# Joining the adjacency's load with the first graph network: casting transfers, bf16 turns inside the attention

**Trace summary.** How to read it: one execution, slowest core, us unless ns; L and a number is a source line. 1 busy time by engine, 2 the same in 40 slices (tenths; PEclk the granted TensorE clock), 3 DMA queues, 4 the chain that set the end, 5 groups by cost and what they waited for, 6 DMA issues and landing times. The chain is left out here.

```text
span 1483.8 us, 23637 instructions
## 1 busy us (share of the span) xinstructions
PE 1218.5 (82%) x7839; PEld 949.6 (64%) x7839; DVE 1092.2 (74%) x1855; ACT 932.2 (63%) x1146; POOL 467.3 (31%) x528
## 2 busy tenths in 40 slices
PE   5999997389999993559999995489983399999991
PEld 5799996279999993424343442323332199999991
DVE  6557778668898895616759897456788579889884
ACT  4555565246666662289999972599931166666662
POOL 1030000234544543103321522225332234554444
PEclk9999998689999997679999997789995699999996
DMA  9500000457777773203333330158831457777755
GB/s 324 216 1 1 2 1 11 151 172 236 248 250 233 239 215 128 77 29 145 149 132 141 142 144 26 57 202 284 294 127 37 159 182 249 229 254 246 238 167 177
DMA packets 114601, 234.21 MB, mean 158 GB/s; under 512 B 15193, under 2 KB 86257, under 8 KB 104049
## 3 DMA queue, kind: packets, MB, share of 16 engines
q1 hardware_dynamic: 104816, 208.51, 41.5%
q0 software_dynamic: 8832, 24.13, 5.0%
q10 hardware_dynamic: 896, 0.86, 0.3%
HBM read 179.40 MB, written 54.07 MB: 157 GB/s over the span
## 5 line engine op out<-in xcount | busy, mean ns | idle before, releaser
L1101 ACT ACTIVATE hid_x<-ps_hx,b_sb 128x256 f32<-128x256 f32 x368 | 154.6, 473 | 176.8 <-PE ps_hx L963 176.8
L961 PE MATMUL ps_hx<-rows_hi_x,w_hi_x 128*128 128x256 f32 x736 | 205.4, 279 | 2.8 <-DVE rows_lo_x L1126 2.8
L961 PE MATMUL ps_yx<-w_hi_x,hid_hi_x 128*128 128x256 f32 x736 | 207.6, 282 | 0.0
L1476 POOL COPY near<-xn 128x64 f32<-128x64 f32 (+1 forms) x128 | 113.3, 891 | 296.8 <-PE ps_att_enc L1506 168.4
L963 PE MATMUL ps_hx<-rows_hi_x,w_lo_x 128*128 128x256 f32 x736 | 204.9, 278 | 0.0
L962 PE MATMUL ps_hx<-rows_lo_x,w_hi_x 128*128 128x256 f32 x736 | 204.9, 278 | 0.0
L962 PE MATMUL ps_yx<-w_lo_x,hid_hi_x 128*128 128x256 f32 x736 | 203.8, 277 | 0.0
L963 PE MATMUL ps_yx<-w_hi_x,hid_lo_x 128*128 128x256 f32 x736 | 203.7, 277 | 0.0
L1576 DVE TENSOR_TENSOR edge<-edge,adjT 128x2048 f32<-128x2048 f32 x64 | 147.3, 2321 | 56.2 <-ACT edge L1444 56.1
L1438 ACT ACTIVATE edge<-f,f_half 128x2048 f32 x96 | 185.9, 1987 | 0.0
L1444 ACT ACTIVATE edge<-edge 128x4096 f32<-128x4096 f32 x48 | 172.5, 3601 | 0.0
(11 more groups left out here) (286 smaller groups left out, 2768.1 us busy)
## 6 DMA issues: line engine op xcount, KB each, us to landing
kept_dram<-x SPq DMA_DIRECT2D x32, 1024.0 KB, 3.9
x<-kept_dram SPq DMA_DIRECT2D x32, 1024.0 KB, 4.9
xn<-in_L_ffn_w SPq DMA_DIRECT2D x23, 1024.0 KB, 5.8
xnT<-in_L_ffn_w SPq DMA_DIRECT2D x23, 1024.0 KB, 7.2
xn<-in_L_ffn_W SPq DMA_DIRECT2D x23, 1024.0 KB, 5.5
xnT<-in_L_ffn_W SPq DMA_DIRECT2D x23, 1024.0 KB, 7.2
adj_rows<-in_adj SPq DMA_DIRECT2D x16, 1024.0 KB, 5.1
got_c<-results SPq DMA_DIRECT2D x16, 512.0 KB, 7.3
```

The costliest lines, as they stand in the source:

```text
L961: nc.tensor.matmul(out, w_hi, x_hi, start=start, stop=False)
L1101: nc.scalar.activation(hid[:, m, :], ps_h[:, m, :], ACT.Relu, bias=b1_sb[:, u, m:m + 1]).then_inc(hid_full, 1)
L1476: nc.gpsimd.tensor_copy(g.near[:, j % g.NEAR, 0:DH], k.xn[:, j, ds((hp * 2 + q) * DH, DH)]).then_inc(near_ready, 1)
```

**Timings so far.**

- median of 3 runs: 1490.66 us
- profiled execution: its own time: 1485.55 us
- profiled execution: span of its records: 1483.8 us
- mean granted TensorE clock: 0.911
- PE (matmul) busy: 1218.5 us (82%)
- DVE (VectorE) busy: 1092.2 us (74%)
- ACT (ScalarE) busy: 932.2 us (63%)
- POOL (GpSimd) busy: 467.3 us (31%)
- last transfer of an adjacency row block issued: 56 us
- first convolution starts: 86.71 us
- attention's last product read by VectorE: 246.41 us

**Reference program.**

```python
def _L0_gnn_ref(x, adj_a, adj_b, W_sa, a_sa, W_gcnb, b_gcnb, Wa, ba, Wb, bb):
    type_sum_a = adj_a @ x
    type_sum_b = adj_b @ x
    attn_a = sigmoid(concatenate([type_sum_a, x], axis=1) @ Wa.T + ba)
    attn_b = sigmoid(concatenate([type_sum_b, x], axis=1) @ Wb.T + bb)
    h = x @ W_sa
    s_left, s_right = h @ a_sa[0, :Hd], h @ a_sa[0, Hd:]
    scores = s_left[:, None] + s_right[None, :]
    e = where(adj_a != 0, exp(-leaky_relu(scores, 0.01)), 0.0)
    attn = e / (sum(e, axis=1, keepdims=True) + 1e-05)
    x_a = attn @ h
    x_b = adj_b @ (x @ W_gcnb) + b_gcnb
    return sigmoid(attn_a * x_a + attn_b * x_b)

x = x + _L0_gnn_ref(_layernorm(x), adj, adj, ...)
x = x + _L0_ffn_ref(_layernorm(x), ...)      # 8 experts, 2 of them per token
x = x + _L1_gnn_ref(_layernorm(x), adj, adj, ...)
x = x + _L1_ffn_ref(_layernorm(x), ...)      # 8 experts, 2 of them per token
```

**Patch.** The two blocks become one. The adjacency's row blocks come in by transfers of the GpSimd queue that cast f32 to bf16, into three buffers of half the size. TensorE turns them in bf16 (`turn`, eight squares to a PSUM bank). Only row blocks 0 to 2 are turned before the first convolution; block 4q+3 is turned behind the first convolution of quarter q, and the three first ones of quarter q+1 in half blocks behind steps of quarter q's attention. ScalarE and VectorE each carry half of a turned block straight from PSUM into `mask` (three buffers in place of two, `mask_out`), so that the casts from `adjT` to `mask` fall away, and GpSimd casts `mask` to the bytes of `adjT` (`one_byte`), for which the first `cut` of each quarter waits. `s_left` is built from `small` by multiplying a broadcast column with the identity, behind the values. The convolution has two PSUM banks in place of four. The `b1` vectors are loaded by the sync queue and turned later; the first vector loads come ahead of the weights. The diff, cut to its core:

```diff
@@ -121,50 +121,75 @@
...
-def phase_load(k, I):
+def phase_gnn0(k, I):
...
-    RING = 4
-    GR = NT // 4
...
-    EARLY = 2
-    LEFT_AT = [5, 8, 11, 14]
-    by_act = lambda i, g: i < EARLY or g % 2 == 0
...
+    Q = 4
+    QT = NT // Q
+    QW = QT * P
+    W = CONV_W
+    XR = 4
+    ROWS = 3
+    MASKS = 3
+    RAW, RING = 4, 3
+    HT = NT // 2
+    TURN_AT = {2: (0, 0), 4: (0, 1), 6: (1, 0), 8: (1, 1), 10: (2, 0), 12: (2, 1)}
+    ACT_AT, DVE_AT = {4: 0, 8: 1, 12: 2}, {6: 0, 10: 1, 14: 2}
...
-                        sp.wait_ge(adj_ps, (i - RING + 1) * GR)
-                    sp.dma_start(adj_rows[:, i % RING, :], I["adj"][i * P:(i + 1) * P, :]).then_inc(adj_in[i % RING], 16)
+                sp.dma_start(b1_rows[:, 0, :], I["L0_ffn_b1"].rearrange("e (m p) -> (e m) p", p=P)).then_inc(b1_in, 16)
+                sp.dma_start(b1_rows[:, 1, :], I["L1_ffn_b1"].rearrange("e (m p) -> (e m) p", p=P)).then_inc(b1_in, 16)
...
+
+                def row_in(i):
+                    pool.dma_start(adj_b[:, i % ROWS, :], I["adj"][i * P:(i + 1) * P, :]).then_inc(adj_in[i % ROWS], 16)
+
+                def one_byte(i):
+
+                    pool.wait_ge(mask_act, i + 1)
+                    pool.wait_ge(mask_dve, i + 1)
+                    g.tensor_copy(k.adjT[:, :, i * P:(i + 1) * P], mask[:, i % MASKS].bitcast(F32)).then_inc(byte_ready, 1)
+                    if i + ROWS < NT:
+                        pool.wait_ge(turn_ps, 2 * i + 2)
+                        row_in(i + ROWS)
+
...
+                pool.wait_ge(consts, 3)
+                g.tensor_copy(ident_b[:], k.ident[:]).then_inc(consts, 1)
                 pool.wait_ge(vec_sb, 1)
...
-                pool.wait_ge(scored, 2 * KC)
-                for c in range(KC):
-                    g.tensor_scalar(left_w[:, c, :], k.ones[:], vec6[:, c, 5:6], None, ALU.mult).then_inc(left_ready, 1)
-                pool.wait_ge(consts, 10)
+                pool.wait_ge(x_in[1], 16)
+                for i in range(ROWS):
+                    row_in(i)
+                g.iota(iota_i[:], pattern=[[1, P]], base=0, channel_multiplier=0).then_inc(consts, 1)
+                g.iota(lane_i[:], pattern=[[1, 1]], base=1, channel_multiplier=1).then_inc(consts, 1)
+                g.iota(spare_i[:], pattern=[[P, ST]], base=TOP * N + 1, channel_multiplier=1).then_inc(consts, 1)
+                g.memset(k.below[:], float(BLK)).then_inc(consts, 1)
...
+                for i in range(MASKS):
+                    one_byte(i)
+                pool.wait_ge(tile_ready, NT)
+                for n in range(NT):
+                    g.tensor_scalar(k.x[:, n, :], k.x[:, n, :], 0.5, None, ALU.add).then_inc(half_up, 1)
+                for i in range(MASKS, NT):
+                    one_byte(i)
...
-                def turn(i):
-                    pe.wait_ge(adj_in[i % RING], 16 * (i // RING + 1))
-                    for g in range(GR):
-                        if i:
-                            pe.wait_ge(adj_sb_act if by_act(i - 1, g) else adj_sb_dve, evacuated(i - 1, g))
-                        for j in range(4):
-                            ins = t.transpose(ps_adj[:, g, j * P:(j + 1) * P],
-                                              adj_rows[:, i % RING, (4 * g + j) * P:(4 * g + j + 1) * P], k.ident[:])
-                        ins.then_inc(adj_ps, 1)
+                def turn(i, s):
+
+                    if s == 0:
+                        pe.wait_ge(adj_in[i % ROWS], 16 * (i // ROWS + 1))
+                    if i:
+                        pe.wait_ge(mask_dve if s else mask_act, i)
+                    for j in range(HT):
+                        ins = t.transpose(ps_turn[:, s, j * P:(j + 1) * P], adj_b[:, i % ROWS, (s * HT + j) * P:(s * HT + j + 1) * P], ident_b[:])
+                    ins.then_inc(turn_ps, 1)
...
-                    elif n == 1:
-                        pe.wait_ge(b1_sb, 2)
-                    else:
-                        pe.wait_ge(proj_sb, n - 1)
+                    elif n >= 4:
+                        pe.wait_ge(proj_sb, n - 3)
...
+                def values(n):
+                    if n < 4:
+                        pe.wait_ge(proj_sb, NT - 3 + n)
+                    else:
+                        pe.wait_ge(h_sb, n - 3)
+                    for c in range(KC):
+                        ins = t.matmul(proj(n)[:, 0:D], k.xnT[:, c, n * P:(n + 1) * P], k.w_sa[:, c, :],
+                                       start=(c == 0), stop=(c == KC - 1))
+                    ins.then_inc(h_ps, 1)
+
                 def left(q):
-                    pe.wait_ge(left_ready, KC)
-                    pe.wait_ge(pair_sb, NT // 2)
-                    if q >= 2:
+
+                    if q == 0:
+                        pe.wait_ge(proj_sb, NT)
+                        pe.wait_ge(b1_sb, 2)
+                    elif q >= 2:
                         pe.wait_ge(left_sb, q - 1)
-                    for c in range(KC):
-                        ins = t.matmul(ps_x[:, q % 2, :], left_w[:, c, :], k.xnT[:, c, q * 512:(q + 1) * 512],
-                                       start=(c == 0), stop=(c == KC - 1))
+                    for u in range(4):
+                        ins = t.matmul(ps_x(q)[:, u * P:(u + 1) * P], small[:, 4 * q + u, 3:4].to_broadcast([P, P]), k.ident[:],
+                                       start=True, stop=True)
                     ins.then_inc(left_ps, 1)
...
+                def convolve(i):
+                    pe.wait_ge(mask_act, i + 1)
+                    pe.wait_ge(mask_dve, i + 1)
+                    if i < 2:
+                        pe.wait_ge(h_sb, NT - 3 + i)
+                    else:
+                        pe.wait_ge(conv_sb, i - 1)
+                    for j in range(NT):
+                        t.matmul(conv(i)[:, 0:W], mask[:, i % MASKS, j, :], conv_hi[:, j, :], start=(j == 0), stop=False)
+                        ins = t.matmul(conv(i)[:, 0:W], mask[:, i % MASKS, j, :], conv_lo[:, j, :], start=False, stop=(j == NT - 1))
+                    ins.then_inc(conv_ps, 1)
...
-                for i in range(EARLY):
-                    turn(i)
-                    project(i)
+                pe.wait_ge(consts, 4)
+                for n in range(4):
+                    project(n)
+                for s in range(2):
+                    turn(0, s)
                 pairs(1)
-                for i in range(EARLY, NT):
...
+                for i in range(1, 3):
+                    for n in range(4 * i, 4 * i + 4):
+                        project(n)
+                    for s in range(2):
+                        turn(i, s)
+                for n in range(12, NT):
+                    project(n)
...
+                for n in range(NT // 2):
+                    values(n)
+                for q in range(4):
+                    left(q)
+                for n in range(NT // 2, NT):
+                    values(n)
+
+                for q in range(Q):
+                    convolve(q * QT)
+                    for s in range(2):
+                        turn(q * QT + 3, s)
+                    for i in range(q * QT + 1, (q + 1) * QT):
+                        convolve(i)
+                    for j in range(NT):
+                        m = q * NT + j
+                        if q + 1 < Q and j in TURN_AT:
+                            u, s = TURN_AT[j]
+                            turn((q + 1) * QT + u, s)
+                        pe.wait_ge(edge_ready, m + 1)
+                        if m == 0:
+                            pe.wait_ge(cols_done, 1)
+                            pe.wait_ge(h_sb, NT)
+                            pe.wait_ge(left_sb, 4)
+                        for i in range(q * QT, (q + 1) * QT):
+                            if j == 0 and q:
...
+                for name, row, count in rows:
+                    act.dma_start(vec_rows[row:row + count, :], rows_of(I, name, count)).then_inc(rows_in, 16)
+                act.dma_start(w_conv[:, :, 0:D], I["L0_gnn_W_gcnb"].rearrange("(c p) n -> p c n", p=P)).then_inc(w_in, 16)
+                act.dma_start(a_sa[:], I["L0_gnn_a_sa"].to_broadcast([P, 2 * D])).then_inc(w_in, 16)
+                act.dma_start(k.w_sa[:], I["L0_gnn_W_sa"].rearrange("(c p) n -> p c n", p=P)).then_inc(w_in, 16)
...
+                def mask_out(i):
+                    act.wait_ge(turn_ps, 2 * i + 1)
+                    if i >= MASKS:
+                        act.wait_ge(conv_ps, i - MASKS + 1)
+                        act.wait_ge(byte_ready, i - MASKS + 1)
+                    s.activation(mask[:, i % MASKS, 0:HT, :], ps_turn[:, 0, :].rearrange("p (j t) -> p j t", t=P), ACT.Copy).then_inc(mask_act, 1)
...
+                for n in range(4):
+                    high_proj(n)
+                mask_out(0)
+                pairs(1)
+                for i in range(1, 3):
+                    for n in range(4 * i, 4 * i + 4):
+                        high_proj(n)
+                    mask_out(i)
```

(129 more changed lines are left out.)

349 lines of the change are left out of this document (97 added, 252 removed).

**Effect.** Faster: a run takes 1.4% less time than it did.

The changed kernel took 1468.74 us (median of 4 runs, 1466.53 to 1471.67) against 1490.08 us before: 21.3 us less, ratio 0.9861 with a 95% interval of 0.9839 to 0.9883. Compared again on two further occasions it took 1473.53 us (ratio 0.9891, 0.9867 to 0.9915) and 1468.57 us (0.9864, 0.9842 to 0.9886). The gain is 17 to 22 us by the medians; the forecast was 11 us, to 1479.5, with 1472 as its lower bound.

A forecast was written before the change was run, and what follows sets the result against it. TensorE was taken to bound the kernel where the change acts. From 1490.7 us, 28 off ahead of the first convolution, 12 back for moved turns and 5 for waits gave near 1479.5 us, range 1472 to 1489.

The forecast's parts named there:

- the half: Turns on TensorE: a bf16 turn estimated at half the f32 one's 1.75 us, 0.85 to 1 us.
- The rest of the kernel stays.: Everything outside the changed first-network stretch was claimed to keep its time, with no gain or loss.
- The front gains 28 us.: Ahead of the first convolution: turns leave and it should start near 58 us, 28 us earlier.
- the idle time at the block boundary: Ahead of the first convolution: 1.27 us idle at the block boundary goes.
- the form of `s_left`: Ahead of the first convolution: the form of `s_left` saves some 3 us.
- 13 turns come back, some 12 us, and new waits cost 5 us.: Between convolutions and attention: 13 turns at 0.85 to 1 us on TensorE's path; waits of 1 to 1.5 us per quarter.
- GpSimd's copy to bytes: First cut of a quarter waits for it: about 7 us a copy, fitting narrowly within four convolutions' 16 us.
- the forecast's way to a slower kernel: GpSimd's copies take 10 us or more, or casting transfers come late; quarters stall 4 to 6 us more: 1494 us.
- the 2.6 us a quarter of the forecast: VectorE in the first network: about 2.6 us more work per quarter.

The follow-up runs named there:

- five variants of the change: Bf16 alone 1476.31 us, changed with turns twice 1478.12, bf16 and new order 1479.34, changed with old load order 1471.14, bf16 and new order with rows held back 1477.27.
- three variants that are not joined: Kernel before with bf16 loads and turns: alone 1476.31 us; with reordered first loads 1479.34; with those and the first row blocks issued later 1477.27.

**Why the prediction was wrong on the size.**

The direction and the mechanism held: TensorE's turns of the adjacency left the stretch ahead of the first convolution, came back in part among the attention's products, and the kernel got faster. The forecast gain was 11 us, to 1479.5 us; the measured one was 21.3 us, to 1468.74 (ratio 0.9861, 95% 0.9839 to 0.9883), and 16.9 and 22.3 us when compared twice more.

**The main cause.** The turns cost TensorE half: 16 squares take 0.89 us in bf16 where they took 1.75 us in f32, on the engine that bounds the first network. With the bf16 loads and turns alone, all 16 left in the old place, the kernel took 1476.31 us against 1490.38, ratio 0.9901 (0.9874 to 0.9928), and the attention ended at 236.1 us instead of 246.4. That is 10.3 of the 14.9 us that the whole change takes off the first network, and 14.1 of the 16.9 us by which the changed kernel was faster on that chip (ratio 0.9891, 0.9867 to 0.9915, so that the times alone do not tell the two apart). The prediction took the half for an estimate, with no row of a bf16 turn to lean on, and it came out. The other 4.6 us at the attention's end come from the joined program together with the earlier x: with the old order of the first loads in the joined kernel the attention ended at 235.5 us, only 0.6 us ahead of bf16 alone, and with the new order in the kernel that is not joined it ended at 239.5 us, 3.4 us behind it. Each alone brings next to nothing or costs; both together end it at 231.5.

**"The rest of the kernel stays."** This term was put at nothing without a reason given, and in two of the three comparisons it is the largest miss. The median fell by 21.3 us, the first network got 14.9 us shorter; 6.4 us lie behind it, and 1.6 and 6.2 us when the kernels were compared twice more. In five variants of the change the same difference is 3.0 to 8.0 us, in the kernel before against itself 1.1. The traces show a part of it: from the attention's end to the first product of the second network the kernel before takes 413.7 and 414.3 us, the changed kernel 410.3, 411.3 and 411.2, the five variants 410.3 to 412.7. Over the whole rest they do not: 1237.4 and 1240.4 us before, 1238.4, 1240.1 and 1234.5 after, 1234.8 to 1241.3 in the variants. The later stages scatter by several us between runs of one kernel, and the two traces of the kernel before are of executions below their medians (1485.55 us against 1490.08, and 1488.68 against 1489.40), which can hide a gain. What shortens the later stages stays open. It is there without the joining too (3.8, 5.7 and 6.7 us in the three variants that are not joined); all eight runs that show it load and turn the adjacency in bf16, and none takes that part back.

**"The front gains 28 us."** It gained 30.2 us (86.7 to 56.5), and that it came so near is in part luck. The terms named (16 f32 turns out and three bf16 ones in, the idle time at the block boundary, the form of `s_left`) add up to 29.3 and not 28. What was left out is the first loads: x's first quarter reached VectorE at 4.32 us instead of 7.92, since three weights of 256 KB no longer went ahead of the small vectors. The diff showed the new order and the prediction passed over it. With the old order restored the first convolution started at 60.4 us, so that the terms named are worth 26.3 us, and the attention ended 4.0 us later.

**"13 turns come back, some 12 us, and new waits cost 5 us."** The stretch from the first convolution to the attention's end grew by 15.3 us, from 159.7 to 175.0, where these two terms make 17. TensorE's busy time in it grew by 13.3 us, the turns themselves 11.6 of them; its idle time grew by 2.0 us, from 2.5 to 4.5. So the waits are the term that was too large, 2.0 us in place of 5. GpSimd's copy to bytes took 2.26 us on average and not 7, so its bytes never came late, which is also why the forecast's way to a slower kernel did not occur. VectorE did get more work than the 2.6 us a quarter of the forecast, 4.4 (115.0 to 132.6 us in all), and TensorE's idle time still grew by only 2.0 us. What the turns cost on the path is less sure than their length: done twice, they made the attention end 5.6 us later for 11.6 us of turns, while TensorE's wait for the edges fell from 4.0 to 0.6 us. TensorE time and edge waits do not add.

Together these make 14.9 us in the first network against the 11 forecast: 2.2 from the front, 1.7 from the stretch behind. That alone would have put the kernel near 1475 us, inside the forecast's range, whose lower bound was 1472. The step that failed is the term at nothing for the rest of the kernel, which was off by 6.4 us in this comparison, and next to it the first loads left out and the waits taken too long.

**What to carry to other kernels.**

- Zeros and ones lose nothing in bf16. Where TensorE bounds a stretch, ask for the type of its transposes first: here that one edit made most of the gain, before any reordering.
- A stage that the change does not touch need not keep its time. Set the fall of the medians beside what the changed stage gave in the traces, over all comparisons: here eight of eight differ the same way.
- An earlier input only pays if the engine's next instruction needs nothing else that is late. The same new order of loads was worth 4.0 us in the program that projects first, and was followed by a wait of 4.2 us for the adjacency, and then a granted clock of 0.50, in the one that turns first.
- Do a moved piece of work twice in its new place to see what more of it would cost there. Here the answer was half its length, since the second copy first filled waits; it is not in the busy times, and it is not the price of the first copy either.

**What the runs showed of the hardware.**

A VectorE instruction that reads two tensors of SBUF stood still beside GpSimd's copy. GpSimd's timeline of the changed kernel:

```profile
28.48 1.89 POOL L233 CAST adjT<-mask 128x2048 uint8<-128x2048 f32 x1 [11.00 <-DVE mask L557]
...
91.14 4.03 POOL L233 CAST adjT<-mask 128x2048 uint8<-128x2048 f32 x1 [6.28 <-DVE mask L557]
...
136.27 2.82 POOL L233 CAST adjT<-mask 128x2048 uint8<-128x2048 f32 x1 [7.26 <-DVE mask L557]
```

and VectorE's:

```profile
92.73 0.68 DVE L578 TENSOR_TENSOR e_lo<-xnT,e_hi 128x512 fp32r<-128x512 f32 x1
93.82 1.88 DVE L574 TENSOR_TENSOR xnT<-xnT,adjT 128x512 f32<-128x512 f32 x1 [0.41 <-ACT xnT L447]
...
137.59 2.04 DVE L574 TENSOR_TENSOR xnT<-xnT,adjT 128x512 f32<-128x512 f32 x1
139.56 0.68 DVE L578 TENSOR_TENSOR e_lo<-xnT,e_hi 128x512 fp32r<-128x512 f32 x1
```

and TensorE's behind it:

```profile
140.30 0.39 PE L401 MATMUL ps_gnn<-h_hi,e_hi 128*128 128x258 f32 x1 [0.73 <-DVE e_lo L578]
```

VectorE's `cut` takes 0.68 us as a rule, but 1.88 and 2.04 us here. Both times it ends at 95.70 and 139.63, just over 0.5 us behind the end of GpSimd's copy at 95.17 and 139.09, as if it had begun its work only then. GpSimd's copy takes 1.89 us when nothing of the kind runs beside it, 4.03 when VectorE came first. The mean of the 64 cuts is 744 ns with the copies and 685 before. The Trainium skill, page "SBUF — State Buffer", section "Who interferes with whom", says that the port pair which VectorE and GpSimd share is an exclusive lock. By that rule one of them waits for the whole instruction of the other, and these rows agree. The mean loss is 60 ns a cut, but it falls on three of them: a third takes 2.04 us from 182.98 us. The `e_lo` behind each came late, and TensorE waited 0.36, 0.73 and 0.73 us for it (at 96.36, 140.30 and 185.68 us), 1.8 of the 4.0 us that it waits for edges. GpSimd, which waits 127 us for work, lost nothing by it.

The transfers that are first in the queues share what there is: with the weights ahead of the small vectors x's 512 KB quarters took 9.9 us from issue to landing (median), without them 5.5 us, and 9.7 us in the changed kernel with the old order restored. The Trainium skill, page "DMA: Bandwidth & Descriptors", section "Queues, rings and completion order", says that each transfer engine takes turns between the queues that have work for it; the trace agrees in so far as the queue of ScalarE delayed that of the sync engine.
